# The lead-in of the tail of a decoder layer, reordered on four engines

**Profile.** One profiled execution on the slowest core, in us unless ns is written; L12 is line 12 of the kernel. 1 busy time (PEld: TensorE's weight loads), 2 busy tenths in 40 slices (PEclk: granted clock), 3 DMA queues, 4 the chain that ended last, 5 costly groups with the idle time before them and its releaser, 6 DMA issues.

```text
span 529.7 us, 10737 instructions
## 1 busy us (share of the span) xinstructions
PE 507.3 (96%) x3602; PEld 444.8 (84%) x3602; DVE 426.3 (80%) x876; ACT 308.0 (58%) x845; POOL 268.4 (51%) x216
## 2 busy tenths in 40 slices
PE   4699999999999999999999999999999989899996
PEld 4578888888888888888888888888888857889895
DVE  3868888898988888888888888888888977767675
ACT  4555756575657565656665666566656543536533
POOL 2445755575548454845484557455745535112011
PEclk9989999999999999999999999999999999899999
DMA  8183020002000200010011001000000020000001
GB/s 279 74 344 160 1 85 2 21 1 85 1 21 1 87 1 20 11 77 21 2 29 57 21 2 61 24 22 2 1 1 2 0 80 1 1 1 22 20 1 40
DMA packets 5733, 22.31 MB, mean 42 GB/s; under 512 B 560, under 2 KB 1840, under 8 KB 4144
## 3 DMA queue, kind: packets, MB, share of 16 engines
q1 hardware_dynamic: 5680, 21.64, 11.4%
HBM read 20.59 MB, written 1.05 MB: 41 GB/s over the span
## 4 chain that ended last, share of the span: by engine, by line
PE 90%; DVE 3%; issue 1%; ACT 0%; POOL 0%; POOLq 0%; DVEq 0%; ACTq 0%
PE ps L278 52%; PE ps L333 5%; PE ps L366 4%; PE ps L343 3%; PE ps L380 3%; PE ps L382 3%; PE ps L381 3%; PE ps L473 3%; PE ps L389 3%; PE ps L334 3%; PE ps L450 2%; PE ps L367 1%; PE ps L357 1%; PE ps L345 1%; PE ps L351 1%
## 5 line engine op out<-in xcount | busy, mean ns | idle before, releaser
L1230 POOL TENSOR_TENSOR rot<-rot,con 128x512 f32<-128x512 f32 x64 | 82.0, 1281 | 75.4 <-ACT rot L591 71.6
L591 ACT ACTIVATE rot<-ps 64x512 f32<-64x512 f32 x128 | 76.0, 594 | 47.6 <-DVE rot L850 46.1
L278 PE MATMUL ps<-xh,wh 128*128 128x256 f32 x256 | 79.7, 311 | 6.7 <-DVE wl L938 6.7
L278 PE MATMUL ps<-xl,wh 128*128 128x256 f32 x256 | 73.7, 288 | 0.0
L278 PE MATMUL ps<-xh,wl 128*128 128x256 f32 x256 | 73.7, 288 | 0.0
L1251 POOL TENSOR_TENSOR rstd<-ss,con 128x4 f32<-128x4 f32 x32 | 32.6, 1019 | 79.8 <-DVE ss L912 79.8
L642 ACT ACTIVATE sq<-ps 128x512 f32<-128x512 f32 x32 | 19.1, 598 | 77.8 <-PE ps L382 77.8
L278 PEld LDWEIGHTS ps<-xh,wh 128*128 128x128 f32 x256 | 50.1, 196 | 12.2 <-issue 12.1
L881 DVE RECIPROCAL enzT<-cum 128x256 f32<-128x256 f32 x32 | 56.1, 1753 | 1.1
L278 PE MATMUL ps<-wh,xh 128*128 128x512 f32 x128 | 55.4, 433 | 0.0
L617 ACT ACTIVATE ee<-ps,nmx 128x64 f32<-128x64 f32 x128 | 38.5, 312 | 22.9 <-DVE nmx L893 22.7
(11 more groups left out here) (142 smaller groups left out, 1467.9 us busy)
## 6 DMA issues: line engine op xcount, KB each, us to landing
wraw<-w_pairs SPq DMA_DIRECT2D x7, 1088.0 KB, 4.9
woraw<-wo_pairs SPq DMA_DIRECT2D x8, 256.0 KB, 2.7
ctxf<-ctx_feat SPq DMA_DIRECT2D x1, 2048.0 KB, 7.7
ctxt<-ctx_tok SPq DMA_DIRECT2D x1, 2048.0 KB, 12.2
acc<-x_tok SPq DMA_DIRECT2D x1, 1024.0 KB, 9.1
w1raw<-w SPq DMA_DIRECT2D x1, 1024.0 KB, 13.5
rot<-w SPq DMA_DIRECT2D x1, 1024.0 KB, 4.8
ctxf<-x_feat SPq DMA_DIRECT2D x1, 768.0 KB, 7.8
```

What stands on the lines that cost most here:

```text
L278: mm = pe.matmul(o, a, b, start=first and n == 0, stop=last and n == len(ops) - 1)
L591: return act.activation(o, i, ACT.Copy)
L1230: po.tensor_tensor(heads(dst[:, :]), heads(src[:, :]), sin2, ALU.mult).then_inc(done, 1)
```

**Old kernel.**

| what | value |
|---|---|
| median of 3 runs | 531.03 us (530.05 to 531.7) |
| the profiled execution: time, span | 531.46 us, 529.7 us |
| TensorE busy | 507.3 us (96%) |
| VectorE busy | 426.3 us (80%) |
| ScalarE busy | 308.0 us (58%) |
| GpSimd busy | 268.4 us (51%) |
| share of TensorE in the chain that ended last | 90% |
| 427.4 to 455.0 us: TensorE, VectorE, ScalarE, GpSimd busy | 22.63, 21.86, 10.08, 10.93 of 27.60 us |

**Reference program.**

```python
x = _layernorm(x + attn(x))            # A = mask(rope(q) @ rope(k).T) * scale
                                       # ok = enz * (A @ es); qv = softmax(ok)
                                       # W2 = mask((qv * enz) @ es.T); o = W2 @ v
                                       # o_n = o * rsqrt(mean(o*o) + EPS) * g_norm
                                       # result (o_n * silu(g)) @ Wo.T
x = _layernorm(x + softmax(where(mask, x @ ctx.T / 16, -1e30)) @ ctx)
h = gelu(x @ w1 + b1)
x = _layernorm(x + sigmoid(x @ rw + rb) * (h @ w2 + b2))
```

**Patch.** No instruction is added or removed; calls move within the streams of TensorE, ScalarE, VectorE and GpSimd. On VectorE the gated outputs of unit 30 come before the scaled scores of unit 31, the low part of these outputs comes before the first memory maximum, and the moments and the norm of batch 1 leave the last step. On ScalarE the turned outputs come before the exponentials, and w2's high part before the last squares. On GpSimd w2's low part starts before the root of batch 1. On TensorE the output projection of unit 30 is in one piece, the first half of `turn_memory(0)` goes between the token weights and the outputs, and the projection of unit 31 goes ahead of the turn of x2.

```diff
--- before.py
+++ after.py
@@ -544,25 +544,27 @@
                     turn_scores(LAST)
                     memory_scores(0, 1)
                     turn_probs(LAST)
-                    project_out(LAST - 1, [0])
+                    project_out(LAST - 1)
                     token_weights(LAST)
-                    project_out(LAST - 1, [1])
+                    turn_memory(0, [0])
                     outputs(LAST)
 
                 for u in range(LAST):
                     step(u)
                 last_step()
-                turn_memory(0)
+                turn_memory(0, [1])
+                readout(0)
                 turn_x1(1)
-                readout(0)
                 turn_outputs(UNITS - 1)
                 memory_scores(1, 0)
                 memory_scores(1, 1)
+                project_out(LAST)
                 turn_x2(0)
-                project_out(LAST)
+                turn_memory(1, [0])
                 for b in range(B - 1):
                     hidden(b, range(FT - 2))
-                    turn_memory(b + 1, [0])
+                    if b > 0:
+                        turn_memory(b + 1, [0])
                     hidden(b, range(FT - 2, FT))
                     turn_memory(b + 1, [1])
                     if b + 2 < B:
@@ -796,8 +798,8 @@
                     off_diagonal(LAST)
                     gate_tanh(LAST, 1)
                     values(LAST, 1)
+                    outputs_turned(LAST - 1)
                     exp_scores(LAST)
-                    outputs_turned(LAST - 1)
                     exp_memory(0, 0)
                     exp_memory(0, 1)
                     square_sums(LAST)
@@ -805,15 +807,15 @@
                 for u in range(LAST):
                     step(u)
                 last_step()
-                square(UNITS - 1)
-                memory_turned(0)
                 act.wait_ge(ld_w2, 16)
                 for half in range(2):
                     f = slice(half * FT // 2, (half + 1) * FT // 2)
                     copy(w2h[:, f, :], w2s[:, f, :]).then_inc(w2_hi, 1)
+                square(UNITS - 1)
+                memory_turned(0)
                 outputs_turned(UNITS - 1)
+                exp_memory(1, 0)
                 x2_turned(0)
-                exp_memory(1, 0)
                 exp_memory(1, 1)
                 for b in range(B - 1):
                     gelu(b)
@@ -1150,35 +1152,35 @@
                 def last_step():
                     causal_scores(LAST)
                     accumulate(LAST - 2)
+                    gated(LAST - 1)
                     scaled_scores(LAST)
-                    gated(LAST - 1)
                     max_scores(LAST)
+                    low_outputs(LAST - 1)
                     max_memory(0, 0)
+                    slot_weights(LAST)
+                    max_memory(0, 1)
+                    accumulate(LAST - 1)
+                    causal_weights(LAST)
                     gates(LAST, 1)
-                    moments_x1(1)
-                    low_outputs(LAST - 1)
-                    max_memory(0, 1)
-                    slot_weights(LAST)
-                    causal_weights(LAST)
-                    norm_x1(1)
-                    accumulate(LAST - 1)
 
                 for u in range(LAST):
                     step(u)
                 last_step()
                 memory_turned(0)
+                moments_x1(1)
                 mean_square(LAST)
+                norm_x1(1)
+                gated(LAST)
                 x1_turned(1)
-                gated(LAST)
                 add_memory(0)
                 low_outputs(LAST)
                 norm_x2(0)
                 max_memory(1, 0)
                 low_x2(0)
                 max_memory(1, 1)
+                accumulate(LAST)
                 moments_x1(2)
                 norm_x1(2)
-                accumulate(LAST)
                 router(0)
                 for b in range(B - 1):
                     memory_turned(b + 1)
@@ -1304,7 +1306,6 @@
 
                 def last_step():
                     inverse_root(LAST - 1)
-                    root(1, var1, root1, t_var1, t_root1)
                     low_w1(1)
 
                 def low_w1(half):
@@ -1331,10 +1332,11 @@
                 for u in range(LAST):
                     step(u)
                 last_step()
+                low_w2(0)
+                root(1, var1, root1, t_var1, t_root1)
                 inverse_root(LAST)
-                low_w2(0)
+                low_w2(1)
                 root(0, var2, root2, t_var2, t_root2)
-                low_w2(1)
                 root(2, var1, root1, t_var1, t_root1)
                 for b in range(B - 1):
                     low_h(b, FT // 2 - 1)
```

**Predicted.** TensorE, the longest engine, stands three times in the 28 us before the first hidden product; savings of 1.2, 1.2, 1.9 and 1.2 us make 5.5, less 1.5 for new waits and a little given back: 527.4 us, between 525.7 and 530.0.

**After the run.** Run time went down by 0.72%.

The changed kernel took 527.16 us (526.83 to 527.86 in six runs) against 531.34 us before, a ratio of 0.9928 with a 95% interval from 0.9913 to 0.9944. The prediction was 527.4 us. Its executions also lie closer together: 1.0 us apart, where those of the kernel before in the same comparison span 2.0 us.

What follows compares the result with a forecast made beforehand.

Steps and rivals of the forecast that it cites:

- The collision of the norm and the w2 instruction: Before the turn of x2: second norm of batch 0 no longer beside GpSimd's w2 split, TensorE's 1.93 us wait goes, 1.9 us.
- The first two waits: After the last unit's scores: TensorE's 1.56 and 1.22 us for unit 30's gated outputs and their low part, about 1.2 us each.
- The slow projection behind the third wait: Projection after the 1.93 us wait: 0.214 us a matmul looks like the lower clock; at the upper, twelve about 1.2 us shorter.
- New waits: At the hidden product, following closely on turned x2, its ScalarE copy and VectorE's low part, an exponential ahead: 1.5 us taken off.
- The prediction's way to a slower time: w2 work meets another norm: one or two pairs cost 2 us more each, squares wait 2 us; near 533 us, slower 0.05.
- Nothing behind the stretch stops the gain: From the first hidden product on: each microsecond saved before it should reach the end.
- later stages give a little back: Behind the first hidden product: a little of the about 4 us gain is lost again, no size given.

**Why the prediction was right, and which of its steps was not.**

The time was forecast at 527.4 us and measured at 527.16, a gain of 4.18 us against the 3.6 us that were forecast from the 531.03 us then known. The direction and most of the mechanism were right; the parts of the sum were not all right. How near the two gains lie is in part chance: the median of the kernel before was 531.34 us in these runs and 530.51 and 530.61 us in two later groups.

The main cause of the gain is that TensorE's waits of 1.56, 1.22 and 1.93 us in the stretch from the last attention unit's scores to the first hidden product of the FFN are broken up: its waits there add up to 4.71 us before and 2.11 us after, and the stretch went from 28.07 to 24.64 us. Of the three the last is the best shown. In the kernel before, the second norm of batch 0 (two VectorE instructions) took 2.74 us because GpSimd's second half of w2's low part ran from 449.71 to 452.05 us; TensorE waited for it. In the changed kernel it takes 0.74 us.

- **The collision of the norm and the w2 instruction, put at 1.9 us: right.** With the second half of w2's low part alone put back beside the norm in the changed kernel, the norm took 2.79 us again and the kernel 529.25 us instead of 527.16, a ratio of 0.9972 (0.9957 to 0.9987) instead of 0.9928. With the same instruction alone moved behind the norm in the kernel before, the norm took 0.74 us, TensorE's wait of 1.93 us went, and the ratio was 0.9978 (0.9961 to 0.9996). In that kernel it met the norm of batch 2 instead, which took 2.80 us and made TensorE wait 0.74 us. In these three collisions the norm ends 0.47 us after the GpSimd instruction (452.52 and 452.05, 450.20 and 449.73, 458.14 and 457.67 us). An earlier norm beside a GpSimd instruction of 1.29 us took only 1.35 us and ended 0.47 us after it as well. So it is held until the other is over, not slowed in proportion: of the pair that took 2.74 us the first instruction alone has 2.42 us and the second its usual 0.40. The Trainium skill, "SBUF — State Buffer", section "SBUF: two separate sides", calls the port pair of VectorE and GpSimd "an exclusive lock, not a bandwidth split", which goes for the whole instruction to whichever starts first, GpSimd's or a VectorE instruction in a 2-port mode or with two SBUF inputs; by that rule the blocked one runs when GpSimd's is over, and the traces agree: GpSimd's started 0.07 us ahead of the norm in each of the three, and the norm ended 0.47 us behind it. The gated outputs, which read PSUM, did not suffer: they took 1.13 us beside the first half of w2's low part and 1.12 us with GpSimd idle.
- **The first two waits, put at 1.2 us each from the order of the outputs alone: this step failed.** The prediction said that placing unit 30's gated outputs ahead of the scaled scores, and ScalarE's copy of the turned outputs ahead of the exponentials, would bring both. With only these calls moved, the wait of 1.56 us became 0.21, but the one of 1.22 us came back as 1.65 us two steps later, at the token weights: on VectorE the moments of batch 1 and the second memory maximum still stood ahead of the slot weights. The kernel took 530.73 us, a ratio of 0.9996 (0.9980 to 1.0011). The order is still worth something where the clock is alike: 1.28 us of the stretch in one profiled execution, and 530.74 against 532.22 us between the executions with a mean granted clock of 0.992; but eight of its ten executions had this clock, and seven of 26 of the kernel before. So about 1.3 to 1.5 us came of the 2.4 that were summed, and at the median nothing. The whole change has no wait longer than 0.21 us from these outputs to the product of the weights and values; it also moves the moments and the norm of batch 1 out of the last step and the slot weights ahead of the second maximum, which the prediction left out of its sum. That these moves are what removes the wait is read from the order in the trace; they were not run alone.
- **The slow projection behind the third wait, put at 1.2 us: right in kind, but not a fixed sum.** It was read from a step of 0.214 us a matmul (eleven starts over 2.14 us). In the profile of before the granted clock was 0.52 from 453 to 456 us, behind the wait of 1.93 us. Against an execution of the kernel with only the outputs' order changed, where the clock held behind the same wait, that cost 0.97 us up to the hidden product, and 0.3 us more in the first hidden products. A second execution of that same kernel, with the same waits, had the clock fall to 0.55 behind its wait of 1.64 us at the token weights and lost 1.45 us there. The fall is thus not settled by the order of the program alone. The Trainium skill, "TensorE: Matmul & The Clock Gate", section "What's actually happening", says of the warm-up at a kernel's start that one and the same kernel measures different numbers of slow matmuls from run to run; these two executions differ in the same way in the middle of a kernel, by 1.45 us.
- **New waits, taken off at 1.5 us: right in size by luck.** They came to 0.98 and 0.71 us, but only the first was foreseen. That one, ahead of the hidden product, was 0.98 us, with the half memory turn of 0.44 us moved into the gap besides. With the old order of the turn of x2, the projection and the memory turn put back alone, the stretch up to the hidden product was 1.29 us shorter and the span behind it 0.48 us longer, 526.64 us in all, which the intervals do not tell from 527.16. The other, 0.71 us for the gated outputs of the last unit, was not foreseen. In front of it the scale of the readout, 2 elements a partition, took 1.19 us instead of 0.23 beside the first half of w2's low part, and all that follows on VectorE came later. That this collision makes that wait is read from the trace and was not tried. The prediction's way to a slower time, w2 work that meets another norm at 2 us a pair, came in this small form only.
- **Nothing behind the stretch stops the gain: right; that later stages give a little back: not so.** The saving of 3.43 us up to the hidden product is there at the end, with 0.74 us more: 0.44 us of a memory turn that moved ahead, and 0.30 us of hidden products that ran at the lower clock before. The waits of TensorE are none from there on, before as after.

The two small edits together, the outputs' order and the later w2 instruction, took 528.18 us at the median, with single executions from 526.72 to 529.3 us. The best are at the level of the whole change (526.83 to 527.86 us). In the slowest, the profiled one, the clock had fallen behind the wait of 1.65 us, which cost 1.42 us. What the rest of the diff adds is seen in the profile of the whole change: no wait above 0.98 us in this stretch, and no fall of the clock there. The timed executions of the two small edits lean the same way (526.72 and 527.18 us at the highest mean clock, 0.997, and 529.14 and 529.15 us at the lowest, 0.993), but that they spread for this reason alone is not shown, as only profiled ones have a clock by stretch.

**What to carry to other kernels.**

A norm or a scale on VectorE from SBUF to SBUF that takes several times its usual time is read against GpSimd's timeline: if it ends just behind a GpSimd instruction, move that instruction into a gap of VectorE or beside instructions that read PSUM, and look at what it meets there, for a tiny instruction in a chain can be held to the end of GpSimd's too, as here one of 2 elements a partition for 1.19 us. Do not add up TensorE's waits in a lead-in where engines pass work round; after one wait is gone, walk the in-order streams to the next instruction that is held up, as here 1.22 us came back as 1.65. Waits of TensorE cost more than their length where its clock falls behind them, and not in each execution, so one profiled execution can show a gain that the median does not have, and the median can hide one. That a kernel without long waits is also the steadier one is not shown: the changed kernel's executions lie within 1.0 us, but with the w2 instruction put back beside the norm, and no wait above 0.99 us in its profile there, they spread over 2.0 us.

**What the runs showed of the hardware that was not expected.**

- A VectorE instruction on 2 elements a partition took 1.19 us instead of 0.23 beside a GpSimd instruction, and ended 0.03 us after it (440.19 and 440.16 us). One on 1 element a partition took 0.15 us beside a GpSimd instruction of 2.38 us, as it does without one.
- TensorE's granted clock fell to 0.52, 0.55 and 0.50 in stretches behind waits of 1.93, 1.64 and 1.65 us, with matmuls at about half the pace, and in another execution it stayed at 1.00 behind waits of 1.65 and 1.93 us.
